# Cross attention with its queries fetched in one transfer, context splits at iterations' ends, and context loads on ScalarE's queue

### Which function is being tuned?

```python
# x: 8 x 64 x 512, context: 8 x 1601 x 512, 16 heads of 32
q = split_heads(layernorm(x) @ WQ.T + WQ_b)
k = split_heads(context @ WK.T + WK_b)
v = split_heads(context @ WV.T + WV_b)
scores = einsum('bhqd,bhkd->bhqk', q, k) / sqrt(32)
attn = softmax(where(mask == 0, 1e-9, scores), axis=-1)
out = einsum('bhqk,bhkd->bhqd', attn, v)
x = x + out.transpose(0, 2, 1, 3).reshape(8, 64, 512) @ WO.T + WO_b
```

### What was edited?

Three things. The queries' scratch tensor gets a layout by which a batch's queries come back in one transfer instead of four; that load and the mask's are issued in iteration 5 instead of 3. The context's loads move from SyncE's queue to ScalarE's, each behind the step M of iterations 0 to 3 (before: iterations 0, 1, 2 and 4). The splits C move from the middle of iterations 3 to 5 and the start of 6 to the ends of iterations 2 to 5, between the last job and PV, and the jobs are dealt anew: a key job now follows the last value job of iteration 1. The number of jobs in each iteration stays as it was, save in the first and the last batch.

```diff
--- before.py
+++ after.py
@@ -166,9 +166,12 @@
                 for j in range(CTX_SLOTS):
                     load_context(sp, io, keep, 0, j, j)
 
-                for c in range(NK):
-                    sp.wait_ge(q_ready, c + 1)
-                    sp.dma_start(io["qT"][:, c, :], qT[:, c, :]).then_inc(keep["q_out"], 16)
+
+                sp.wait_ge(q_ready, NK)
+                for odd in range(2):
+                    for rows in range(2):
+                        sp.dma_start(io["qT"][rows * S:(rows + 1) * S, odd, :, :],
+                                     qT[odd * S:(odd + 1) * S, :, :]).then_inc(keep["q_out"], 16)
 
             @block.vector
             def _(dve):
@@ -249,14 +252,14 @@
 
 
 
-def iteration(p, jobs, early=(), middle=(), start=False):
+def iteration(p, jobs, early=(), middle=(), late=(), start=False):
 
 
 
     read = [("O", p - 2)] if p >= 2 or not start else []
     low, product = ([("L", p - 1)], [("PV", p - 1)]) if p >= 1 or not start else ([], [])
     return (read + [("S", p)] + low + [("M", p)] + list(jobs[:1]) + list(early) + list(jobs[1:2]) + [("E", p)]
-            + list(middle) + list(jobs[2:3]) + [("H", p)] + list(jobs[3:]) + product)
+            + list(middle) + list(jobs[2:3]) + [("H", p)] + list(jobs[3:]) + list(late) + product)
 
 
 def keys_of(c, *pieces, mark=""):
@@ -272,21 +275,21 @@
 
     if first:
         out = (keys_of(3, 0) + [("C0", NC - 1)] + keys_of(3, 1) + [("Q0",), ("A0",)] + keys_of(0, 2, 3)
-               + iteration(0, keys_of(0, 0, 1) + keys_of(1, 2) + values_of(0) + keys_of(1, 3) + values_of(1, 2, 3, 4), start=True)
-               + iteration(1, values_of(5, 6, 7, 8, 9, 10, 11, 12), start=True))
+               + iteration(0, keys_of(0, 0, 1) + keys_of(1, 2) + values_of(0) + keys_of(1, 3) + values_of(1, 2, 3, 4, 5), start=True)
+               + iteration(1, values_of(6, 7, 8, 9, 10, 11, 12) + keys_of(1, 0), start=True))
     else:
-        out = (iteration(0, keys_of(1, 2) + values_of(8) + keys_of(1, 3) + values_of(9))
-               + iteration(1, values_of(10, 11, 12)))
+        out = (iteration(0, keys_of(1, 2) + values_of(9) + keys_of(1, 3) + values_of(10))
+               + iteration(1, values_of(11, 12) + keys_of(1, 0)))
     if not more:
-        for p, (c, j) in enumerate(((1, 0), (2, 2), (2, 0), (3, 2)), 2):
-            out += iteration(p, keys_of(c, j, j + 1))
+        out += iteration(2, keys_of(1, 1) + keys_of(2, 2)) + iteration(3, keys_of(2, 3, 0)) + iteration(4, keys_of(2, 1) + keys_of(3, 2))
+        out += iteration(5, keys_of(3, 3))
         return out + iteration(6, []) + iteration(7, []) + [("O", NP - 2), ("L", NP - 1), ("PV", NP - 1), ("O", NP - 1)]
-    out += iteration(2, keys_of(1, 0, 1) + keys_of(2, 0, 1))
-    out += iteration(3, keys_of(2, 2, 3) + keys_of(3, 2, 3), middle=[("C", 0)])
-    out += iteration(4, values_of(0, 1, 2, mark="'"), middle=[("C", 1)])
-    out += iteration(5, values_of(3, 4, 5, mark="'"), middle=[("C", 2)])
-    out += iteration(6, keys_of(0, 0, 1, 2, mark="'") + values_of(6, mark="'"), early=[("C", 3)])
-    out += iteration(7, keys_of(3, 0, mark="'") + keys_of(0, 3, mark="'") + keys_of(3, 1, mark="'") + values_of(7, mark="'"),
+    out += iteration(2, keys_of(1, 1) + keys_of(2, 0, 1, 2), late=[("C", 0)])
+    out += iteration(3, keys_of(2, 3) + keys_of(3, 2, 3) + values_of(0, mark="'"), late=[("C", 1)])
+    out += iteration(4, values_of(1, 2, 3, mark="'"), late=[("C", 2)])
+    out += iteration(5, values_of(4, 5, 6, mark="'"), late=[("C", 3)])
+    out += iteration(6, keys_of(0, 0, 1, 2, mark="'") + values_of(7, mark="'"))
+    out += iteration(7, keys_of(3, 0, mark="'") + keys_of(0, 3, mark="'") + keys_of(3, 1, mark="'") + values_of(8, mark="'"),
                      early=[("Q",)], middle=[("A",)])
     return out
 
@@ -427,9 +430,7 @@
             @block.sync
             def _(sp):
                 def small(b):
-                    for odd in range(2):
-                        for rows in range(2):
-                            sp.dma_start(q_raw[rows * S:(rows + 1) * S, odd], io["qT"][odd * S:(odd + 1) * S, :, bass.ds(b * S, S)]).then_inc(q_in, 16)
+                    sp.dma_start(q_raw[:], io["qT"][:, :, :, b * S:(b + 1) * S]).then_inc(q_in, 16)
 
                 def mask(b):
                     for half in range(2):
@@ -454,7 +455,7 @@
                         for j in range(SLOTS, NC):
                             sp.wait_ge(ctx_ready[j - SLOTS], 1)
                             load_context(sp, io, keep, 0, j, j % SLOTS)
-                        sp.wait_ge(keep["q_out"], 16 * NK)
+                        sp.wait_ge(keep["q_out"], 64)
                         small(0)
                         mask(0)
                         sp.sem_inc(out_free, 2)
@@ -464,21 +465,14 @@
                         turn(a, p, 0)
                         if p == 1 and not a.first:
                             store(a)
-                        if p < SLOTS and a.more:
-                            sp.wait_ge(ctx_ready[p if p else NC - 1], b + 1)
-                            load_context(sp, io, keep, b + 1, p, p)
-                        if p == SLOTS and a.more:
+                        if p == 4 and not a.first:
+                            sp.wait_ge(out_stored, 16 * b)
+                            sp.sem_inc(out_free, 1)
+                        if p == 5 and a.more:
                             sp.wait_ge(q_ready, b + 1)
                             small(b + 1)
                             sp.wait_ge(mask_ready, b + 1)
                             mask(b + 1)
-                        if p == 4:
-                            if not a.first:
-                                sp.wait_ge(out_stored, 16 * b)
-                                sp.sem_inc(out_free, 1)
-                            if a.more:
-                                sp.wait_ge(ctx_ready[0], b + 2)
-                                load_context(sp, io, keep, b + 1, NC - 1, 0)
                     if not a.more:
                         turn(a, NP - 1, 1)
                         sp.wait_ge(o_read, 2 * NP * B)
@@ -492,7 +486,7 @@
             def _(act):
                 def queries(b):
 
-                    act.wait_ge(q_in, 64 * b + 64)
+                    act.wait_ge(q_in, 16 * b + 16)
                     for h in range(4):
                         nc.scalar.activation(q_s[:, 0, h::4, :], q_raw[:, h // 2], ACT.Copy,
                                              scale=const[:, C_HALF32 + h % 2:C_HALF32 + h % 2 + 1]).then_inc(q_hi, 1)
@@ -549,6 +543,13 @@
                             act.wait_ge(job_done, a.before(n) + 1)
                             bank = a.bank(n)
                             n += 1
+                        if s[0] == "M" and s[1] <= SLOTS and a.more:
+                            piece = s[1]
+                            if piece < SLOTS:
+                                act.wait_ge(ctx_ready[piece if piece else NC - 1], a.b + 1)
+                            else:
+                                act.wait_ge(ctx_ready[0], a.b + 2)
+                            load_context(act, io, keep, a.b + 1, piece, piece % SLOTS)
                         if s[0] in ("K", "K'"):
                             keys(bank, s[1], s[2])
                         elif s[0] in ("V", "V'"):
@@ -2132,7 +2133,7 @@
         value = np.ascontiguousarray(value)
         arrays["in_" + name] = value
         io[name] = nc.dram_tensor("in_" + name, value.shape, mybir.dt.from_np(value.dtype), kind="ExternalInput").ap()
-    io["qT"] = nc.dram_tensor("scratch_qT", (P, NK, T), F32, kind="Internal").ap()
+    io["qT"] = nc.dram_tensor("scratch_qT", (P, 2, NK, T), F32, kind="Internal").ap()
     io["attn"] = nc.dram_tensor("scratch_attn", (B, S, D), F32, kind="Internal").ap()
     io["q_rel"] = nc.dram_tensor("scratch_q_rel", (B * NP, P, P), F32, kind="Internal").ap()
     io["sums"] = nc.dram_tensor("scratch_sums", (T + P, D), F32, kind="Internal").ap()
```

### Where does the old version spend its time?

How to read it: one execution, slowest core, us unless ns; L and a number is a source line. 1 busy time by engine, 2 the same in 40 slices (tenths; PEclk the granted TensorE clock), 3 DMA queues, 4 the chain that set the end, 5 groups by cost and what they waited for, 6 DMA issues and landing times. The chain is left out here.

```text
span 1386.0 us, 26616 instructions
## 1 busy us (share of the span) xinstructions
PE 1196.5 (86%) x11338; PEld 762.7 (55%) x11338; DVE 898.9 (65%) x1365; ACT 833.2 (60%) x994; POOL 74.0 (5%) x41
## 2 busy tenths in 40 slices
PE   5898998998989989989898648977366799999995
PEld 2444554555555545545454324845244778888883
DVE  5446756666667557666575525355678899999982
ACT  3445866667667667676676614303044578888872
POOL 0000000000000000000000000021011101111110
PEclk9999999999999999999999869888687799999998
DMA  6327466576584665664854570610124599999982
GB/s 238 88 61 153 75 150 124 104 133 124 108 168 79 150 113 107 134 128 100 168 88 80 100 264 5 169 46 1 38 81 179 179 334 369 364 366 362 365 294 46
DMA packets 305845, 216.11 MB, mean 156 GB/s; under 512 B 238000, under 2 KB 264240, under 8 KB 305584
## 3 DMA queue, kind: packets, MB, share of 16 engines
q1 hardware_dynamic: 303424, 208.92, 57.2%
q0 software_dynamic: 2304, 5.51, 2.0%
HBM read 148.34 MB, written 12.58 MB: 116 GB/s over the span
## 5 line engine op out<-in xcount | busy, mean ns | idle before, releaser
L675 PE MATMUL x_ring<-wv_s,ctx_s 128*128 128x512 f16 (+1 forms) x1248 | 279.9, 381 | 0.0
L675 PE MATMUL x_ring<-ctx_s,wk_s 128*128 128x402 f16 x1536 | 270.6, 334 | 3.8 <-DVE ctx_s L124 2.3
L1623 DVE SCALAR_TENSOR_TENSOR e_w<-e_raw,e_w 128x2048 f16<-128x2048 f32 x90 | 204.2, 2286 | 27.7 <-ACT e_w L1619 27.7
L675 PEld LDWEIGHTS x_ring<-ctx_s,wk_s 128*128 128x128 f16 x1536 | 146.9, 98 | 125.0 <-issue 16.8
L675 PEld LDWEIGHTS x_ring<-wv_s,ctx_s 128*128 128x128 f16 (+1 forms) x1248 | 122.1, 99 | 148.4 <-issue 9.1
L1619 ACT ACTIVATE e_w<-e_raw 128x2048 f16<-128x2048 f32 x90 | 169.5, 1902 | 0.0
L1831 PE MATMUL e_ps<-e_outT,e_w 128*128 128x128 f16 x2880 | 165.6, 220 | 2.6 <-DVE e_w L1623 1.4
L1831 PEld LDWEIGHTS e_ps<-e_outT,e_w 128*128 128x128 f16 x2880 | 163.5, 99 | 3.3 <-DVE e_w L1623 1.6
L675 PE MATMUL x_ps_o<-x_v,x_probT 128*128 128x64 f16 (+1 forms) x2496 | 91.3, 199 | 63.0 <-issue 38.8
L582 DVE SCALAR_TENSOR_TENSOR x_v<-x_ring,x_v 128x512 f16<-128x512 f32 (+1 forms) x104 | 71.5, 688 | 101.0 <-ACT x_v L505 101.0
L675 PEld LDWEIGHTS x_ps_o<-x_v,x_probT 128*128 128x128 f16 (+1 forms) x2496 | 87.2, 102 | 82.2 <-issue 59.3
(11 more groups left out here) (257 smaller groups left out, 1305.2 us busy)
## 6 DMA issues: line engine op xcount, KB each, us to landing
e_raw<-in_w SPq DMA_DIRECT2D x90, 1024.0 KB, 7.4
ctx_raw<-in_ctxT SPq DMA_DIRECT2D x32, 804.0 KB, 5.8
x_mask_raw<-in_mask SPq DMA_DIRECT2D x16, 400.2 KB, 5.2
x_q_raw<-scratch_qT SPq DMA_DIRECT2D x32, 64.0 KB, 3.0
x_probT<-x_prob_s SPq DMA_TRANSPOSE x128, 4.0
scratch_q_rel<-p_x SPq DMA_DIRECT2D x8, 256.0 KB, 3.8
scratch_q_rel<-p_attnT SPq DMA_DIRECT2D x8, 256.0 KB, 3.9
q_rel<-scratch_q_rel SPq DMA_DIRECT2D x4, 512.0 KB, 6.9
```

The costliest lines, as they stand in the source:

```text
L675: last = nc.tensor.matmul(out, a(i), b(j), start=(start and n == 0), stop=(stop and n == 2))
L1623: self.nc.vector.scalar_tensor_tensor(out=self.part(n, 1), in0=self.raw[:, n % RAW], scalar=W_SCALE, in1=self.part(n, 0), op0=ALU.mult, op ...
```

### How fast was the old version?

| what | us |
|---|---|
| time, median of 3 runs (lowest, highest) | 1395.19 (1392.55, 1396.2) |
| profiled execution: its time, its span | 1388.2, 1386.0 |
| PE, DVE, ACT busy (share of the span) | 1196.5 (86%), 898.9 (65%), 833.2 (60%) |
| mean granted TensorE clock | 0.928 of full |
| start of cross attention's first and last job | 133.3 and 775.0 |
| split of one context piece: ScalarE, VectorE | 1.53, 1.83 (26 each) |
| transposing transfer, issue to landing | 4.0 (128) |
| context, mask and query load, issue to landing | 5.8 (32), 5.2 (16), 3.0 (32) |
| start of PV to start of the next jobs: after a pause of 1.41 us, after one of 4.53 us | 465.46 to 467.83, 501.37 to 505.67 |

### Did it help?

Faster: a run takes 1.2% less time than it did.

The kernel took 1376.77 us (median; 1373.32 to 1380.89) where the one before took 1394.07 us in the same comparison. The ratio is 0.9876, 95% interval 0.9844 to 0.9908: 17 us faster, where 40 us were forecast.

What follows compares the result with a forecast made beforehand. The prediction took PE to set the pace in the cross attention, nearly without a gap except at two places of each batch. Sum: 1395 - 50 (pauses and clock) + 10 (short pauses coming back) = 1355 us, range 1337 to 1380.

Steps and rivals of the forecast that it cites:

- The loads cause the pause in iteration 4, and without them there it goes: SyncE's queue, iteration 4: four query loads (3.69 us) and masks delay the transposing transfer; PV's 4.53 us lateness can go.
- A key job behind the last value tile hides the 1.41 us: Iteration 1: a key job covers PV's 1.41 us wait for VectorE's low half of the last value tile.
- Behind their new place they cost short pauses: Iteration 6: query and mask loads, now ahead of its low half, add to short pauses of 1 to 2 us a batch.
- At most 60, rather 50 us to be had: Seven batches: at most 1.4 + 4.5 + 2.6 = 8.5 us each, 60 us; with the mean pause, nearer 50 us.
- The mean of 2.9 us taken for the long pause: Late PV starts of iteration 4's kind: 34.4 us over 12 pauses, used to put the gain nearer 50 us.
- The lower clock: Behind iteration 4's pause, PV and the next jobs run slower: 2.6 us a batch, counted as gain.
- About 10 us come back as short pauses: Iterations 3 to 6: late splits and moved loads cause pauses of 1 to 2 us a batch, about 10 us in all.
- The context's loads on ScalarE's queue cost nothing: ScalarE: its four issues a batch cost it under 1 us each, off the path.

### Why was the prediction wrong?

The main cause of the gain: the query and mask loads no longer make a long pause. In the kernel before, SyncE's queue ran a chain in each batch: turn the high half of a pair's exponentials, load the next batch's queries (four issues, 3.69 us) and mask, turn the low half. The product with the values, which waits for the chain's end, started 13.2 us after the high half was written (488.2 to 501.4) and 4.0 us late in the mean, and in that batch it took 2.24 us instead of 1.30, at a granted clock of 0.50 (1.2 GHz) from 501.4 to 504.0 us, behind 4.5 us of idle time. In the kernel after, that chain takes 11.0 us (419.3 to 430.3) in an iteration with 0.94 us more matmul work, and the pause is 0.22 us. A pause of 1.41 us for the last value tile fell to 0.37 us as well. A batch fell from 92.89 to 89.25 us, which is 25.5 us over seven batches. The start gave 8.6 us of it back by the medians (11 by the ratios).

That would make 14 to 17 us, beside 17.3 measured. The match with the upper end is in part luck: the profiled execution of the kernel before took 1388.2 us, less than any timed run of it, so its batches are at the short end.

- *"The loads cause the pause in iteration 4, and without them there it goes"*: right. With only the loads moved, the pause before that product went from 4.0 us to 0.
- *"A key job behind the last value tile hides the 1.41 us"*: right in the main: that wait is gone, and 0.37 us of other causes stands in its place.
- *"Behind their new place they cost short pauses"*: right only with the rest of the change. With the move alone the pause came back two iterations later (3.0 us), and the time was 1397.2 beside 1397.1 us: no gain. With the new order of jobs and splits alone it was 1386.7 us. Both together, with the context's loads on ScalarE's queue but with four query loads, gave 1377.0 us with a good start; one query load instead of four brought another 8.9 us, 1368.2 us. The move is worth something only beside the others, because each shortens the same chain or delays what it has to meet: the high half is written some 2 us earlier against the product, the queries' issue takes 0.97 instead of 3.69 us, and the iteration is longer.
- *"At most 60, rather 50 us to be had"*: right in size, by two errors of opposite sign. A batch lost 7.6 us to pauses and clock (92.9 less the 85.3 us of a batch without a pause), 53 us over seven. The mean of 2.9 us taken for the long pause was over twelve pauses, of which five stood in the last batch and one before another product; the six of the steady batches had a mean of 4.0. The lower clock cost about 2.1 us a batch, not 2.6.
- *"About 10 us come back as short pauses"*: this term was mis-sized. 4.0 us a batch are left (89.25 less 85.3), 28 us over seven. The pause in front of the product of iteration 5 was foreseen (0.88 us): its low half waits for the split on VectorE. Not foreseen was the wait of 1.3 us for a PSUM bank: split (1.83 us), low half (1.82) and maxima (1.83) now stand one behind the other on VectorE, and the keys of the next job wait behind all three. With the split cut to 8 columns both went to 0, but the batch stayed at 89.2 us, since the product of iteration 6 then paused 2.25 us: the transfers put a second bound right behind the first.
- *The start* had no term in the sum at all. The new layout was counted as one load instead of four; that its stores now wait for the last chunk and hold up the first batch was in the diff and was passed over. With the stores issued by chunk again the kernel took 1368.2 us, 8.6 us less.
- *"The context's loads on ScalarE's queue cost nothing"*: right, and they gain nothing that can be measured: with them on SyncE's queue it was 1378.7 beside 1376.8 us. The Trainium skill's page "DMA: Bandwidth & Descriptors", section "Issuing engines are not separate DMA queues", says of loads issued from several engines that this "will only save the time on the sequencer it takes to initiate the DMA"; the trace agrees, with 0.5 us a batch.

With the two terms at their measured sizes the sum is 1394 - 53 + 28 + 8.6 = 1378 us (1380 with 11 us for the start), beside 1376.8. So the prediction had the mechanism of the long pause right; what failed was the term for what comes back, 10 us instead of 28, and the missing term for the start.

What stays open is how much sooner the masks would land without the query load ahead of them; no kernel loaded one without the other. Nor did a run separate the new order of the jobs from the late splits.

### What carries over to other kernels?

When a load is moved out of the way of a critical transfer, follow the whole chain at its new place: what is issued ahead of it, when the next critical transfer is ready, and when it is due. A pause that moves is worth nothing; it goes only when the chain gets shorter or meets a longer stretch of work. And where a layout is changed to make the reads cheap, price its writes at the start: count what they wait for, and what stands in the queue behind them.

### What did the runs show of the hardware?

A transposing transfer that is issued with nothing large ahead of it was ready after 3.9 us. Behind the queries and the mask (1 MB) it took 5.9 us in the kernel after, and 7.8 us where it was issued 3 us earlier. The landings in one steady batch of six kernels (us from the start of the span; issue plus the time to landing, which the profile gives to 0.1 us) show what it waits for:

| kernel | second mask load landed | transposing transfer issued | landed |
|---|---|---|---|
| before | 500.0 | 494.77 | 501.3 |
| before, the loads moved alone | 433.5 | 428.43 | 434.8 |
| before, the new steps alone | 404.0 | 398.96 | 405.3 |
| after, four query loads | 423.5 | 418.46 | 424.8 |
| after | 428.9 | 424.35 | 430.3 |
| after, VectorE's split cut to 8 columns | 427.7 | 421.23 | 429.0 |

It landed 1.3 us behind the second mask load in all six, however long ago it had been issued (4.5 to 6.5 us before that, as the masks took longer or it was ready earlier). The queries had landed before: at 425.5 in the kernel after, 3.4 us ahead of the masks. Behind a context load of 804 KB issued 1 us ahead of it, a transposing transfer took 6.3 us and landed 1.5 us behind that load; with 3.6 us between the two issues it took 3.8 us. So with large loads shortly ahead it is their landing that sets its own, and not when the low half is ready. The Trainium skill's page "DMA: Bandwidth & Descriptors", section "Queues, rings and completion order", has it that each DMA engine consumes a queue's descriptors in ring order; by that the transfer waits for the loads' descriptors, and the numbers agree.

The 32 matmuls of the query stage, which the change doesn't touch, took 13.97 us in the four traces without context loads on ScalarE's queue and 15.93 to 16.38 us in the five with them (single ones up to 1192 instead of 592 ns, at a granted clock shown as 1.00 both times). With the context's loads put back on SyncE's queue the first product with the values started at 105.81 instead of 106.67 us, so it is worth about 1 us there; no run tested why.
